# A decoder block on one core: head-major query and key rows become dimension-first, roots move to GpSimd, two sequences are loaded early, a third score bank

**Trace summary.** One profiled execution on the slowest core, in us unless ns is written; L12 is line 12 of the kernel. 1 busy time (PEld: TensorE's weight loads), 2 busy tenths in 40 slices (PEclk: granted clock), 3 DMA queues, 4 the chain that ended last, 5 costly groups with the idle time before them and its releaser, 6 DMA issues. The chain is left out here.

```text
span 1016.1 us, 14622 instructions
## 1 busy us (share of the span) xinstructions
PE 797.2 (78%) x5192; PEld 610.8 (60%) x5200; DVE 683.6 (67%) x1193; ACT 568.2 (56%) x890; POOL 136.1 (13%) x106
## 2 busy tenths in 40 slices
PE   4737999999388988989989642676969983995798
PEld 3535888888267777777777422353636652442798
DVE  1372899998547676676685652356868856896697
ACT  2436998885353664674564510333535562884994
POOL 1005000000052011011010044004040001230000
PEclk9966999999789999999999965688979996998799
DMA  9432000000000000500000059999779900000012
GB/s 251 151 97 94 1 1 1 1 1 1 10 1 1 11 22 22 67 21 22 21 21 32 32 118 95 152 105 108 76 74 107 77 3 6 0 1 0 21 63 83
DMA packets 79732, 50.04 MB, mean 49 GB/s; under 512 B 30411, under 2 KB 79051, under 8 KB 79307
## 3 DMA queue, kind: packets, MB, share of 16 engines
q1 hardware_dynamic: 73884, 43.70, 27.9%
q10 hardware_dynamic: 5783, 5.49, 3.3%
HBM read 33.37 MB, written 15.40 MB: 48 GB/s over the span
## 5 line engine op out<-in xcount | busy, mean ns | idle before, releaser
L1297 DVE TENSOR_REDUCE a_top<-a_ps_s 128x4 f32<-128x480 f32 x128 | 78.5, 651 | 77.6 <-PE a_ps_s L1399 76.8
L1086 PE MATMUL c_ps_o<-c_wv,c_squares 128*128 128x256 f32 x768 | 107.5, 293 | 28.2 <-DVE c_squares L988 28.2
L1086 PEld LDWEIGHTS c_ps_o<-c_wv,c_squares 128*128 128x128 f32 x768 | 99.5, 196 | 41.2 <-DVE c_squares L988 20.3
L1066 PE MATMUL c_ps_h<-c_xk,c_wk 128*128 128x512 f32 x384 | 106.0, 417 | 0.0
L1269 ACT ACTIVATE a_probs<-a_ps_p 120x512 f32<-120x512 f32 x128 | 70.7, 591 | 60.5 <-PE a_ps_p L1413 60.1
L1399 PE MATMUL a_ps_s<-k_pack,q_pack 97*128 97x120 bf16 x512 | 54.4, 237 | 55.8 <-DMA k_pack<-mask_add 31.7
L982 DVE TENSOR_TENSOR c_square<-c_square,c_ps_h 128x512 f32<-128x512 f32 x64 | 43.8, 684 | 75.1 <-ACT c_square L839 74.6
L1399 PEld LDWEIGHTS a_ps_s<-k_pack,q_pack 97*128 97x128 bf16 x512 | 36.7, 106 | 82.0 <-DMA k_pack<-mask_add 32.6
L839 ACT ACTIVATE c_square<-c_ps_h 128x512 f32<-128x512 f32 x64 | 38.3, 599 | 84.0 <-PE c_ps_h L1066 84.0
L1066 PEld LDWEIGHTS c_ps_h<-c_xk,c_wk 128*128 128x128 f32 x384 | 73.8, 202 | 13.9 <-DVE c_square L982 0.5
L1765 PE MATMUL o_ps<-w_out,o_hi 128*128 128x256 f32 x256 | 63.6, 289 | 16.3 <-DVE o_lo L1733 16.2
(11 more groups left out here) (267 smaller groups left out, 1823.3 us busy)
## 6 DMA issues: line engine op xcount, KB each, us to landing
q_pack<-q_parts SPq DMA_DIRECT2D x90, 128.0 KB, 6.6
q_parts<-c_q_parts SPq DMA_DIRECT2D x24, 256.0 KB, 2.1
k_pack<-k_parts SPq DMA_DIRECT2D x90, 60.0 KB, 6.8
xs<-in_x SPq DMA_DIRECT2D x4, 1024.0 KB, 13.0
out<-xs SPq DMA_DIRECT2D x16, 256.0 KB, 2.2
k_parts<-s_k_parts SPq DMA_DIRECT2D x6, 480.0 KB, 7.4
s_ctx<-in_ctx SPq DMA_DIRECT2D x2, 960.0 KB, 10.0
context_values<-x1s SPq DMA_DIRECT2D x2, 960.0 KB, 6.2
```

Source lines behind the costliest of these rows:

```text
L1066: last = pe.matmul(ps_h[h % 2][:], w_k[w_part][:, k, h * P:(h + 1) * P], k_parts[x_part][:, k, :], start=(n == 0 and k == 0), stop=(n == l ...
L1086: last = pe.matmul(ps_o[j // 2][:, j % 2, :], squares[x_part][:, k % RING, j * P:(j + 1) * P], w_v[w_part][:, k, :], start=(k == 0 and n = ...
L1297: dve.tensor_reduce(top[:, tile, quad * 4:quad * 4 + 4], ps_s[n % 2][:, 0:4 * S2].rearrange("p (h s) -> p h s", h=4), AX.X, ALU.max, negat ...
```

**Timings so far.**

- time, median of 3: 1019.5 us (1017.64 to 1021.26)
- profiled execution: 1017.88 us, span 1016.1 us, granted clock 0.896
- busy: PE 797.2 us (78%), DVE 683.6 us (67%), ACT 568.2 us (56%), POOL 136.1 us (13%)
- DMA queue q1: 73,884 packets, 43.70 MB, 27.9% of 16 engines' span
- all DMA: 79,732 packets, 30,411 of them under 512 bytes
- attention, 597.6 to 626.7 us: PE busy 4.79 us, clock 0.50, DMA share 1.13
- attention, 626.7 to 680 us: PE busy 36.45 us, clock 0.67, DMA share 1.03
- attention, 680 to 740 us: PE busy 47.12 us, DVE 44.30 us, clock 0.91, DMA share 1.03
- channel mix, 330 to 560 us: PE busy 206.06 us, clock 0.96, DMA share 0.12

**Reference program.**

```python
# x (16,256,256) f32; ctx (16,120,256); 16 heads of 16; norm(x) = (x - mean) / sqrt(var + 1e-5) over the last axis
def time_channel_mix(x):                       # RWKV layer
    xn = norm(x, ln1); xx = time_shift(xn)
    k, v, r = ((xn * tm + xx * (1 - tm)) @ W.T for tm, W in ((tmk, Wk), (tmv, Wv), (tmr, Wr)))
    x = x + sigmoid(r) * wkv(time_decay, time_first, k, v) @ Wo.T
    xn = norm(x, ln2); xx = time_shift(xn)
    kk = square(relu((xn * f_tmk + xx * (1 - f_tmk)) @ fWk.T))          # 256 -> 1024
    return x + sigmoid((xn * f_tmr + xx * (1 - f_tmr)) @ fWr.T) * (kk @ fWv.T)
x = x + time_channel_mix(norm(x))
q, k, v = norm(x) @ Wq.T, ctx @ xWk.T, ctx @ xWv.T                      # split into 16 heads
x = x + softmax(where(mask, q @ k.T / sqrt(16), -inf)) @ v @ xWo.T
h = gelu(quantize16(norm(x)) @ quantize8(W_in) + b_in)
x = x + quantize16(h) @ quantize8(W_out) + b_out
```

**Change tried.** Stored queries and keys become [part, sequence, channel, token], and the columns of the two weights are permuted so that a head's dimension comes before its number: each row that attention loads is then one piece of 16 heads by all tokens, while each stored piece is one channel of one sequence. Loads of one part are joined into one transfer, as are the three transfers of the maxima. Sequences 0 and 1 are loaded in channel mix; the loads of sequence 2, the values (in two pieces) and the matrices move from ScalarE's queue to SyncE's. Inverse roots are a power of -0.5 on GpSimd, in all norms. The scores rotate through three banks; the transposes share the bank of the output product, which with the residual moves to another place in the step.

```diff
-def root(act, out, in_, chain, at):
-    act.wait_ge(chain.linked, at)
-    act.activation(out, in_, ACT.Sqrt).then_inc(chain.rooted, 1)
+def inverse_root(pool, out, in_, minus_half, chain, at):
+    pool.wait_ge(chain.linked, at)
+    pool.tensor_tensor(out, in_, minus_half, ALU.pow).then_inc(chain.rooted, 1)
...
     chain.wait_root()
-    chain.link(dve.reciprocal(rstd, std))
     refine(chain, dve, rstd, t, vpe)
... prepare_pass, sync
-                        sp.dma_start(dram["k_parts"][part].rearrange("(c p) s -> p c s", p=P)[:, :, some],
-                                     k_parts[:, part, :, some]).then_inc(s["stored"], 16)
+                        for c in range(CC):
+                            sp.dma_start(dram["k_parts"][part, seqs, c * P:(c + 1) * P, :].rearrange("b p s -> p b s"),
+                                         k_parts[:, part, c, some].rearrange("p (b s) -> p b s", s=S2)).then_inc(s["stored"], 16)
...
-                sp.wait_ge(s["stored"], 16 * (1 + STORES * (1 + PARTS)))
+                sp.wait_ge(s["stored"], 16 * (1 + STORES * (1 + PARTS * CC)))
... load_rows
-    for r, (of_q, of_k) in enumerate(TERMS):
-        rows = slice(r * HD, (r + 1) * HD)
-        sp.dma_start(q_pack[rows, :, :], dram["q_parts"][of_q].rearrange("(h d) t -> d h t", d=HD)
-                     [:, :, bass.ds(b * T, T)]).then_inc(came, 16)
-        sp.dma_start(k_pack[rows, :, :], dram["k_parts"][of_k].rearrange("(h d) s -> d h s", d=HD)
-                     [:, :, bass.ds(b * S2, S2)]).then_inc(came, 16)
+    first = 0
+    for part in range(PARTS):
+        copies = PARTS - part
+        rows = slice(first * HD, (first + copies) * HD)
+        sp.dma_start(q_pack[rows, :, :], dram["q_parts"][part, b].rearrange("(o d h) t -> o d (h t)", o=1, d=HD)
+                     .to_broadcast([copies, HD, H * T])).then_inc(came, 16)
+        sp.dma_start(k_pack[rows, :, :], dram["k_parts"][0:copies, b].rearrange("r (d h) s -> r d (h s)", d=HD)).then_inc(came, 16)
+        first += copies
... channel_mix_pass, sync (READY = 2)
-                        sp.dma_start(dram["q_parts"][part].rearrange("(c p) t -> p c t", p=P)[:, :, g * GN:(g + 1) * GN],
-                                     q_parts[g % 2][:, part]).then_inc(s[f"out{g % 2}"], 16)
-                    if g == 1:
+                        for c in range(CC):
+                            sp.dma_start(dram["q_parts"][part, g * GB:(g + 1) * GB, c * P:(c + 1) * P, :].rearrange("b p t -> p b t"),
+                                         q_parts[g % 2][:, part, c, :].rearrange("p (b t) -> p b t", b=GB)).then_inc(s[f"out{g % 2}"], 16)
+                    if 1 <= g <= READY:
... channel_mix_pass, scalar (query_root, called after the differences of group g + 1, goes to gpsimd)
-                        if k == 3 and within(g - 1):
-                            query_root(g - 1)
... attention_pass, sync (SCORE_BANKS = 3, EARLY = 4)
-                    for part in range(PARTS):
-                        sp.dma_start(q_pack[b % SLOTTED][Q_ROWS + part:Q_ROWS + part + 1, :, :],
-                                     top_t[part * H:(part + 1) * H, :]).then_inc(s["top_in"], 16)
+                    sp.dma_start(q_pack[b % SLOTTED][Q_ROWS:Q_ROWS + PARTS, :, :], top_t[:]).then_inc(s["top_in"], 16)
...
-                load(1)
+                values_of(0, slice(0, EARLY))
                 maxima_rows(0)
+                load(2)
+                sp.dma_start(w_o[:], dram["xWo"].rearrange("(k p) n -> p k n", p=P)).then_inc(s["wo_in"], 16)
                 maxima_rows(1)
                 load(3)
+                values_of(1, slice(EARLY, B))
                 load(4)
+                matrix(0)
... attention_pass, vector
                             if within(b + 1, B):
                                 rows_of_maxima(b + 1)
-                            if within(b - 2, B):
-                                residual(b - 2)
...
                     if ahead:
                         split(b + 2)
+                    if within(b - 1, B):
+                        residual(b - 1)
                     normalise(b, i, 0)
... attention_pass, tensor
-                    if n < 2:
-                        wait(pe, s["top"], b, SCORES, SCORES - 2 + n, back=1)
-                    else:
-                        wait(pe, s["top"], b, SCORES, n - 2)
+                    wait(pe, s["top"], b * SCORES + n, back=SCORE_BANKS)
...
-                    if behind:
-                        output(b - 1, 1 - i)
+                        if p == 6 and behind:
+                            output(b - 1, 1 - i)
```

More of the change, by code:

```diff
@@ L142, in norm_factors @@
 def norm_factors(chain, dve, stats, small):
-    msum, var, vpe, t, std, rstd, shift = (small[:, i, :] for i in range(7))
+    msum, var, vpe, t, _, rstd, shift = (small[:, i, :] for i in range(7))
     variance(chain, dve, stats, msum, var, vpe, t)
     chain.wait_root()
-    chain.link(dve.reciprocal(rstd, std))
     refine(chain, dve, rstd, t, vpe)
@@ L150, in norm_factors @@
     return rstd, shift
-NORM_LINKS = VARIANCE_LINKS + 1 + REFINE_LINKS + 1
+NORM_LINKS = VARIANCE_LINKS + REFINE_LINKS + 1
 PRODUCED = 3
@@ L191, in prepare_pass @@
         ps_c, ps_k, ps_v = ([m.ps(f"s_ps_{n}{i}") for i in range(2)] for n in "ckv")
-        s = {n: m.sem("s_" + n) for n in """par_in w_in mask_in mask_add ident ctx_tr ctx_t k k1
+        s = {n: m.sem("s_" + n) for n in """par_in w_in mask_in ident ctx_tr ctx_t k k1
             k_rest k2 k3 v v_out stored stats w_raw_in w_o1_in others w_hi exp_decay decay rows""".split()}
@@ L196, in prepare_pass @@
         FIRST_ROOT = VARIANCE_LINKS
-        SECOND_ROOT = FIRST_ROOT + 1 + REFINE_LINKS + 1 + 3
+        SECOND_ROOT = FIRST_ROOT + REFINE_LINKS + 1 + 3
         def chunks(bank):
@@ L264, in _ @@
                 pool.memset(decay_row[:, :, 0:1], NEG_HUGE).then_inc(s["rows"], 1)
+                inverse_root(pool, rstd, vpe, shared["minus_half"][:], chain, start + FIRST_ROOT)
+                inverse_root(pool, rstd_y, vpe_y, shared["minus_half"][:], chain, start + SECOND_ROOT)
             @block.scalar
@@ L301, in _ @@
                 dve.wait_ge(s["mask_in"], 16)
-                dve.tensor_scalar(mask_add[:], mask_in[:], -1.0, MASKED, ALU.add, ALU.mult).then_inc(s["mask_add"], 1)
+                dve.tensor_scalar(mask_add[:], mask_in[:], -1.0, MASKED, ALU.add, ALU.mult).then_inc(s["others"], 1)
                 dve.wait_ge(s["par_in"], 16)
@@ L381, in projections @@
                     last.then_inc(s["v"], 1)
-                pe.wait_ge(s["ident"], 2)
+                pe.wait_ge(s["ident"], 3)
                 transposes(0, 0)
@@ L673 @@
 X_LEVELS, W_LEVELS = 32767.0, 127.0
-LOADED = 16 * (2 * len(TERMS) + 1)
+LOADED = 16 * (2 * PARTS + 1)
 SLOTTED = 5
@@ L702 @@
 RING = 4
+READY = 2
 def channel_mix_pass(nc, shared, dram):
@@ L715, in channel_mix_pass @@
         squares = [m.sb(f"c_squares{i}", [P, RING, GN], F32R) for i in range(2)]
-        small, q_small = m.sb("c_small", [P, 7, NT]), m.sb("c_q_small", [P, 7, NT])
+        small, q_small = shared["small"], m.sb("c_q_small", [P, 7, NT])
         rstd, shift = small[:, 5, :], small[:, 6, :]
@@ L758, in _ @@
                         wait(sp, s[q_done], g, CC, CC - 1)
-                        sp.dma_start(dram["q_parts"][part].rearrange("(c p) t -> p c t", p=P)[:, :, g * GN:(g + 1) * GN],
-                                     q_parts[g % 2][:, part]).then_inc(s[f"out{g % 2}"], 16)
-                    if g == 1:
-                        sp.wait_ge(s["out0"], 16 * PARTS)
-                        sp.wait_ge(s["ones"], 3)
-                        load_rows(sp, dram, q_pack, k_pack, 0, s["rows_in"])
+                        for c in range(CC):
+                            sp.dma_start(dram["q_parts"][part, g * GB:(g + 1) * GB, c * P:(c + 1) * P, :].rearrange("b p t -> p b t"),
+                                         q_parts[g % 2][:, part, c, :].rearrange("p (b t) -> p b t", b=GB)).then_inc(s[f"out{g % 2}"], 16)
+                    if 1 <= g <= READY:
+                        b = g - 1
+                        sp.wait_ge(s["out0"], 16 * PARTS * CC)
+                        sp.wait_ge(s["ones"], 1 + 2 * READY)
+                        load_rows(sp, dram, q_first[b], k_first[b], b, s["rows_in"])
                 sp.wait_ge(s["wq_in"], 16)
-                sp.wait_ge(s["rows_in"], LOADED)
+                sp.wait_ge(s["rows_in"], READY * LOADED)
                 for i in range(2):
-                    sp.wait_ge(s[f"out{i}"], 16 * PARTS * G // 2)
+                    sp.wait_ge(s[f"out{i}"], 16 * PARTS * CC * G // 2)
             def wait_stored(eng, g):
                 if g >= 2:
-                    eng.wait_ge(s[f"out{g % 2}"], 16 * PARTS * (g // 2))
+                    eng.wait_ge(s[f"out{g % 2}"], 16 * PARTS * CC * (g // 2))
             @block.gpsimd
             def _(pool):
+                inverse_root(pool, small[:, 5, :], small[:, 2, :], minus_half, chain, start + VARIANCE_LINKS)
```

(99 more changed lines are left out.)

36 lines of the change are left out of this document (11 added, 25 removed).

**Effect.** The kernel now needs 7.1% more time.

The changed kernel takes 1093.82 us (median of 4 runs, 1088.59 to 1095.76), the kernel before 1020.38 us beside it: a ratio of 1.0715, 95% interval 1.0671 to 1.0760. It is 73.4 us slower; the forecast was 28 us faster.

The account below looks back on a forecast made before the run. The prediction took loads of many small packets to bound TensorE at the head of attention; -28 - 5 - 2 - 10 + 15 + 2 = -28 us, 991.5 from 1019.5 us; it predicted 992 us, between 970 and 1018.

Parts of the forecast that it names:

- Loads, -28 us: Head of attention: score matmuls wait 31.7 us for loads; large rows and early sequence 1 leave about 4 us, saving 28 us.
- the -30 forecast there without the bank: Attention: 28 us saved on loads and 2 us on its shorter tail, leaving out 5 us for the third score bank.
- Third score bank, -5 us: Attention: a third bank takes some of the 18.3 us that scores wait for the maxima; VectorE nearly full, saving 5 us.
- Table loads, -10 us: Channel mix: without the root's two ScalarE table loads of 1.28 us a group, about 10 us saved over eight groups.
- GpSimd's power is off this path: Channel mix: the power moved to GpSimd was claimed to lie off the path where TensorE waits for the squares; no cost.
- Stores of the keys, +15 us: Before the next pass: 6,144 packets of 240 bytes at 61 ns on 16 engines take 23 us, costing 15 us.
- The +2 us for the query stores: The last query stores, halved to 512 bytes, were to add 2 us.
- Shorter tail of attention, -2 us: End of attention: its shorter tail was to save 2 us.

**Why the prediction was wrong.**

The prediction expected the kernel to be 28 us faster: 28 us from the loads, since some 3,100 small packets a sequence become about 200 large ones, while its other terms cancel. The kernel became 73 us slower, and the main cause is the joining of these loads. The changed kernel loads the three copies of a part in one transfer whose outermost dimension is the copy (two in the second pair), and such transfers keep only a few of the 16 DMA engines at work: the DMA share is 0.22, some 3.5 engines, while a sequence loads, and attention goes at the pace of the loads, with 92.4 us of score matmuls waiting for them instead of 31.7. With one transfer per copy, 16 rows outermost, and nothing else altered the share is 1.03 and the kernel takes 1024.1 instead of 1093.8 us. With the joined transfers cut in two along the heads, which gives the same number of transfers but leaves the copies outermost, the share stays at 0.22 and the one time taken is 1085.7 us. The Trainium skill, page "DMA: Bandwidth & Descriptors", section "Rules for kernel authors", says this: an outermost dimension of size c under 16, its example is a broadcast of c copies, confines the whole transfer to at most c engines. The shares here agree: 0.22 of 16 is three and a half, and the single copy and the output weights load in the same stretch.

The terms of the prediction, one by one:

- *Loads, -28 us.* The step that failed: it priced the loads by their packets, as though 16 engines shared 200 as they had shared 3,100, and kept 4 us of waiting in all. Joined, the work lay on a few engines. Spread over all of them, the loads still cost far more than the packet count says: at the prediction's 61 ns the 200 packets of a sequence would take 16 engines under 1 us, and 11.7 us passed from the first transfer of sequence 2 to its first score matmul. All queues' packets took 31.2% of 16 engines before and 25.0% with one transfer per copy; the 16.4% of the changed kernel is the time of a few engines and no sign that the packets got cheap on all. The waits then only fall from 31.7 to about 20 us: the stop at sequence 1 is gone, but sequences 2, 3 and 4, each asked for only after a row of maxima has come back or behind such a load, are waited for 9.0, 7.3 and 4.7 us. With loads spread, the wide roots back on ScalarE and VectorE and the third bank undone (990.0 us), attention up to the hidden layer's first transpose takes 246.1 us instead of 258.9: -13 us against the -30 forecast there without the bank.
- *Third score bank, -5 us.* Wrong in sign. Alone, three banks against two are worth 10.5 us (1024.1 against 1034.6 us). But the bank was taken from the transposes, which now share one with the output product, and for that the residual moved; the transposes then stop TensorE for 0.99 us in each step. With this whole part undone the kernel falls from 1003.4 to 990.0 us: it costs 11 to 13 us, where the loads do not set the pace. The prediction priced the new bank and not the one that was given up.
- *Table loads, -10 us.* Right in kind and too small: with the query roots put back on ScalarE channel mix takes 307.9 instead of 290.0 us, and the kernel 1024.4 instead of 1003.4. Of the 17.9 us in channel mix, waits for the squares account for 8.9; for the other 9 the same matmuls take longer, and TensorE's granted clock is 0.95 instead of 1.00 in the middle of the pass (1 is the full 2.4 GHz).
- *"GpSimd's power is off this path".* That was said of the query roots, and holds for them. The four wide roots, two of them in prepare, one at the start of channel mix and one at the start of the hidden layer, were put at nothing without a reason. A power of 128x32 takes 5.4 us; the square root and reciprocal that it replaces took 0.23 and 0.35 us. With those four back the kernel goes from 1024.1 to 1003.4 us: they cost 20.7 us.
- *Stores of the keys, +15 us.* Right that finer stores could end prepare, wrong in size. They were priced at 61 ns a packet, a mean over all transfers of the queue. In the measured kernel they are hidden behind the powers (prepare ends at 86.2 us, 0.7 us after the last link of the root chain). With the powers gone and the stores issued at about the time of before, prepare ends at 82.3 and 82.5 us against 77.3: 5 us. The +2 us for the query stores do not show: with all roots back on ScalarE and VectorE, channel mix takes 307.9 us against 307.6 before.
- *Shorter tail of attention, -2 us.* From the last score matmul to the hidden layer's first transpose: 38.6 us before, 38.9 us in the kernel of 990.0 us. It came to nothing.

Together, each step taken on top of the one before: spreading the loads gives back 70 us, the wide roots 21 and the bank's old arrangement 13, from 1093.8 to 990.0 us. What is left of the change is 27 us faster than the kernel before, timed beside it at 1016.6 us. By the two profiles that is 18 us less in channel mix and 13 us less in attention, against 3.5 us more ahead of channel mix.

These 990.0 us are 2.6% less than before (0.9723 to 0.9766). That this is near the forecast of 992 us bears the sum out in no way: four of its terms were off by 8 to 18 us, and the price of the joined transfers, of the wide powers and of the bank given up was not in it at all.

**What to carry to other kernels.**

When transfers are joined, look at the outermost dimension of the new pattern and at the DMA share in a stretch in which it loads while everything waits: a share of 0.22 there meant some 3.5 engines of 16, however few the packets. Look at the GB/s beside it too: with all 16 engines busy the same load moved only 1.8 times as fast. Price a move between engines by the size of each instance (eight powers of 128x4 hid, four of 128x32 did not), and a new buffer by what its room was taken from.

**What the runs showed of the hardware that was not expected.**

- A power on GpSimd takes 5.4 us on 128x32 and about 1.1 us on 128x4.
- The load of a sequence ran at 66 GB/s with a DMA share of 0.22, and at 120 GB/s with a share of 1.03.
- Fewer stops of TensorE in channel mix came with shorter matmuls: 8.9 us fewer waits went with 17.9 us less time, at a granted clock of 1.00 instead of 0.95 in the middle of the pass (1 is the full 2.4 GHz).
- Key stores of 240 bytes were cheaper than the queue's mean of 61 ns a packet: 6,144 packets, with 960 KB of values issued just ahead of them, had let the pass end 17.1 us after the first was issued, where 61 ns on 16 engines make 23 us for the packets alone.
